# Second-layer matmuls of a mixture of experts, turned round: weights stationary, 512 token columns moving

**Profiler page.** How to read it: one execution, slowest core, us unless ns; L and a number is a source line. 1 busy time by engine, 2 the same in 40 slices (tenths; PEclk the granted TensorE clock), 3 DMA queues, 4 the chain that set the end, 5 groups by cost and what they waited for, 6 DMA issues and landing times.

```text
span 349.3 us, 5530 instructions; the slowest of 8 cores (341.0 to 349.3 us)
## 1 busy us (share of the span) xinstructions
PE 330.4 (95%) x2220; PEld 282.9 (81%) x2220; DVE 194.9 (56%) x474; ACT 183.1 (52%) x290; POOL 76.5 (22%) x80
## 2 busy tenths in 40 slices
PE   5899979898999999999799999999999999999996
PEld 3699879665655579998798989999977898999996
DVE  3264533688664155735247855555666776555554
ACT  2777620475656789366006735665405395365650
POOL 4475000236122059952013000000011110000000
PEclk9989965899999998589659989999999999899999
DMA  6992000000000000000000000000000000000001
GB/s 142 358 320 91 3 1 0 2 0 0 3 2 0 2 0 3 0 0 3 0 0 2 0 2 0 3 0 2 0 2 0 2 1 2 0 2 1 2 0 30
DMA packets 3433, 8.55 MB, mean 24 GB/s; under 512 B 448, under 2 KB 1744, under 8 KB 3152
## 3 DMA queue, kind: packets, MB, share of 16 engines
q1 hardware_dynamic: 3408, 8.20, 7.5%
HBM read 7.94 MB, written 0.26 MB: 23 GB/s over the span
## 4 chain that ended last, share of the span: by engine, by line
PE 89%; DVE 4%; ACT 2%; DMA 2%; issue 1%; SPq 1%; POOL 0%; DVEq 0%
PE psum L278 14%; PE psum L270 14%; PE psum L269 13%; PE psum L194 8%; PE psum L198 7%; PE psum L195 7%; PE psum L137 4%; PE psum L705 4%; PE psum L670 3%; PE psum L726 3%; DMA kept_L_w_raw<-in_L_w 2%; PE psum L290 1%; DVE X_s L452 1%; PE psum L1028 1%; PE psum L676 1%
## 5 line engine op out<-in xcount | busy, mean ns | idle before, releaser
L445 DVE TENSOR_TENSOR ffn_gl<-ffn_g,ffn_gh 128x1024 fp32r<-128x1024 f32 x48 | 60.0, 1251 | 79.2 <-ACT ffn_gh L339 79.1
L334 ACT ACTIVATE ffn_g<-psum,small_s 128x512 f32<-128x512 f32 x96 | 63.3, 686 | 72.1 <-PE psum L198 72.0
L270 PE MATMUL psum<-kept_L_w_low,ffn_gh 128*128 128x128 f32 x384 | 96.5, 291 | 0.0
L270 PEld LDWEIGHTS psum<-kept_L_w_low,ffn_gh 128*128 128x128 f32 x384 | 80.0, 208 | 1.5
L452 DVE SCALAR_TENSOR_TENSOR X_s<-psum,cw,X_s 128x128 f32<-128x128 f32 x160 | 45.4, 342 | 28.2 <-PE psum L278 27.8
L269 PE MATMUL psum<-high_L_w,ffn_gh 128*128 128x128 f32 x256 | 58.0, 272 | 0.0
L339 ACT ACTIVATE ffn_gh<-ffn_g 128x1024 fp32r<-128x1024 f32 x48 | 50.7, 1057 | 1.4
L269 PEld LDWEIGHTS psum<-high_L_w,ffn_gh 128*128 128x128 f32 x256 | 49.4, 193 | 1.4
L269 PE MATMUL psum<-kept_L_w_high,ffn_gh 128*128 128x128 f32 x128 | 37.4, 322 | 4.1 <-DVE X_s L452 4.1
L195 PE MATMUL psum<-xTh,kept_L_w_low 128*128 128x512 f32 x96 | 40.5, 422 | 0.0
L131 POOL TENSOR_TENSOR ln_rstd<-ln_ve,neg_half 128x2 f32<-128x2 f32 x12 | 8.7, 724 | 135.2 <-DVE ln_ve L100 135.2
(11 more groups left out here) (176 smaller groups left out, 480.7 us busy)
## 6 DMA issues: line engine op xcount, KB each, us to landing
kept_L_w_raw<-in_L_w SPq DMA_DIRECT2D x2, 2048.0 KB, 15.4
kept_L_w_raw<-in_L_w SPq DMA_DIRECT2D x8, 256.0 KB, 6.7
cos_sin<-in_cos_sin SPq DMA_DIRECT2D x1, 512.0 KB, 19.2
kept_L_proj_raw<-in_L_proj SPq DMA_DIRECT2D x1, 320.0 KB, 18.7
X_s<-in_X SPq DMA_DIRECT2D x1, 256.0 KB, 3.0
kept_L_qkvo_raw<-in_L_qkvo SPq DMA_DIRECT2D x1, 256.0 KB, 7.0
out<-X_s SPq DMA_DIRECT2D x2, 128.0 KB, 1.9
kept_L_router_raw<-in_L_router SPq DMA_DIRECT2D x1, 128.0 KB, 4.8
```

The source lines that it names most:

```text
L270: t.matmul(sums_of(s, j), tile(m.gh[s % RING][:, k, :], j), w.w2l[:, rows], start=False, stop=False, skip_group_check=True)
L334: a.activation(m.g[s % RING][:, k, :], H[n % HBANKS], ACT.Gelu, bias=w.b1[:, n:n + 1]).then_inc(sig["g_done"], 1)
L445: v.tensor_tensor(m.gl[s % RING][:, :, :], m.g[s % RING][:, :, :], f32(m.gh[s % RING][:, :, :]), ALU.subtract).then_inc(sig["gl"], 1)
```

**Timings so far.**

| | before |
|---|---|
| time, median of 3 runs | 348.35 us (348.32 to 352.52) |
| span of the profiled execution, slowest core | 349.3 us |
| PE busy | 330.4 us (95%), 2220 matmuls |
| PEld busy (weight loads, beside PE) | 282.9 us (81%) |
| DVE busy | 194.9 us (56%) |
| ACT busy | 183.1 us (52%) |
| POOL busy | 76.5 us (22%) |
| chain that ended last | PE 89%; L278 14%, L270 14%, L269 13% |
| layer-1 runs in the trace | about 184.8 to 255 us and 276.7 to 349 us |

**Task.**

```python
x = x + 0.5 * moe0(norm(x))      # 4 experts, 128 -> 512 -> 128
x = x + attention0(norm(x))
x = x + 0.5 * moe0(norm(x))
x = x + 0.5 * moe1(norm(x))      # 16 experts, 128 -> 256 -> 128
x = x + attention1(norm(x))
x = x + 0.5 * moe1(norm(x))

def moe(x):
    comb = weights of the two best experts, 0 elsewhere      # tokens x E
    h = gelu(x @ W1[e] + b1[e])                              # for every expert e
    y = h @ W2[e] + b2[e]
    return sum over e of y * comb[:, e]                      # moe1 adds its input as well
```

**Patch.** The second layer takes `W2` as the stationary operand and moves 512 tokens, six matmuls a step where there were 24. Its sums then have output features on the partitions and tokens in the columns, so a token's weight is no longer one number per partition. The combining weights are therefore copied 8 times (layer 1) or 32 times (layer 0) along the columns, transposed, and one DMA per expert spreads that expert's row from 8 (or 32) partitions of SBUF to all 128. Six slots hold such rows. VectorE computes (sum + b2) * row for 512 columns at once. In layer 1 GpSimd adds the terms of experts 1 to 13 to that of expert 0. TensorE transposes the terms back and adds them up in PSUM, and VectorE adds the result to `X` in two halves. The separate product for the second biases goes. The routing steps on VectorE come at other places of the loop, and VectorE's scaling comes ahead of its split in a step.

```diff
-        for k in range(PAIR):
-            rows = slice((n + k) * P, (n + k + 1) * P)
-            for j in range(CH):
-                t.matmul(sums_of(s, j), tile(m.gh[s % RING][:, k, :], j), w.w2h[:, rows], ...)
-                t.matmul(sums_of(s, j), tile(m.gh[s % RING][:, k, :], j), w.w2l[:, rows], ...)
+            for k in range(PAIR):
+                t.matmul(out[:, cols], w.w2h[:, rows[k]], m.gh[ring][:, k, cols], ...)
+                t.matmul(out[:, cols], w.w2l[:, rows[k]], m.gh[ring][:, k, cols], ...)
+            t.wait_ge(sig["gl"], run * steps + s + 1)
+            for k in range(PAIR):
+                ins = t.matmul(out[:, cols], w.w2h[:, rows[k]], m.gl[ring][:, k, cols], ...)
...
+    def turn_back(term, part, opens, closes):
+        for j in range(part * HT, (part + 1) * HT):
+            ins = t.matmul(tile(sums_bank(m, part), j), tile(term, j), m.ident[:, :], is_transpose=True, ...)
...
+def spread_rows(sp, m, w, sig, run, row_in, loaded):
+    E, copies = w.E, P // w.E
+    sp.wait_ge(sig["cwt_s"], run + 1)
+    for e in range(E):
+        if e >= ROW_SLOTS:
+            sp.wait_ge(sig["scaled"], run * (E - 1) + e - ROW_SLOTS + 1)
+        slot = e % ROW_SLOTS
+        row, into = m.cwt[e * copies:(e + 1) * copies, :], m.rows[slot][:, :]
+        row = bass.AP(row.tensor, row.offset, [row.ap[0], [0, E], row.ap[1]])
+        sp.dma_start(into, row).then_inc(row_in[slot], 16)
...
-        return v.scalar_tensor_tensor(x, sums, m.cw[:, j, e:e + 1], x, ALU.mult, ALU.add)
+        return v.scalar_tensor_tensor(out[:, cols], bank[:, cols], w.b2[:, e:e + 1], m.rows[e % ROW_SLOTS][:, cols], ALU.add, ALU.mult)
...
     def scale_expert(e):
+        v.wait_ge(row_in[e % ROW_SLOTS], 16 * w.row_uses(run, e))
         v.wait_ge(sig["y_step"], run * (steps - 1) + (e + 1) * plan.per_expert)
...
-        split_g(s)
         for e in plan.to_scale(s):
             scale_expert(e)
+        split_g(s)
...
 def ffn_pool(g, m, w, sig, run, beside):
+    for e in range(1, plan.summed + 1):
+        g.wait_ge(sig["scaled"], run * (E - 1) + e + 1)
+        g.tensor_tensor(m.total[:, :], m.total[:, :], m.term[e % TERM_SLOTS][:, :], ALU.add).then_inc(sig["summed"], 1)
```

More of the change, by code:

```diff
@@ L10 @@
 from contextlib import ExitStack
+from functools import partial
 import numpy as np
@@ L100, in variance, with after_halves @@
             self.v.tensor_scalar(self.m.ln_ve[:, tiles], self.m.ln_mv[:, tiles, 1], LN_EPS, None, ALU.add).then_inc(self.sig["stats"], 1)
+    def after_halves(self, add):
+        add(0)
+        self.stats(0)
+        self.stats(1)
+        self.aggregate(0)
+        add(1)
+        self.variance(0)
+        self.stats(2)
+        self.stats(3)
+        self.aggregate(1)
+        self.variance(1)
     def after(self, add):
@@ L164, with scaled_before, last_bank, sums_bank @@
 HBANKS, YBANKS = 4, 3
+ROW_SLOTS, TERM_SLOTS = 6, 3
 FFN_SIGNALS = (NORM_SIGNALS + "vstep logits shifted exped cw cwt cwt_s h_done g_done gh gl "
-               "y_step y_last scaled part b2_sum b2_added x_out")
+               "y_step y_last scaled scaled_last summed part turned_back x_out")
 class Plan:
     def __init__(self, E, HT):
-        self.per_expert = HT // PAIR
+        self.E, self.per_expert = E, HT // PAIR
         self.steps = E * self.per_expert
         deep = self.per_expert == 2
[L176 to L179, removed]
+        self.logits, self.turn = (2, 5) if deep else (0, 3)
+        self.biased, self.choice, self.weights = (2, 3, 4) if deep else (0, 0, 1)
+        self.summed = 0 if deep else E - 3
+        self.turned_early = E - 1 if deep else 1
     def to_scale(self, s):
-        return [e for e in range(self.steps // self.per_expert - 1)
-                if min(max(self.per_expert * (e + 1) + self.lag, self.scale), self.steps) == s]
+        if self.per_expert == 2:
+            return {6: [0], 7: [1]}.get(s, [])
+        return {4: [0], 5: [1, 2], 6: [3, 4]}.get(s, [s - 2] if s > 6 else [])
+    def scaled_before(self, s):
+        return sum(len(self.to_scale(u)) for u in range(s))
+def last_bank(m, w, part):
+    return (m.bank[4 + (w.E - 1) % YBANKS], m.bank[0])[part]
+def sums_bank(m, part):
+    return (m.bank[7], m.bank[1])[part]
 def ffn_tensor(t, m, w, sig, run):
@@ L230, in turn_weights @@
         for j in range(CH):
-            ins = t.transpose(tile(low[0:E, :], j), m.cw[:, j, 0:E], m.ident[:, :])
+            ins = t.transpose(tile(low, j), m.cw[:, j, :], m.ident[:, :])
         ins.then_inc(sig["cwt"], 1)
@@ L245, in first_layer, with second_layer @@
             product(H[n % HBANKS], w.w1h[:, cols], w.w1l[:, cols], between).then_inc(sig["h_done"], 1)
[L247 to L254, removed]
+    def second_layer(s):
+        e, n = s // plan.per_expert, s * PAIR
+        first, last = s % plan.per_expert == 0, s % plan.per_expert == plan.per_expert - 1
         if run == 0 and n % w.tiles_per_piece == 0:
@@ L259, in second_layer_high @@
             t.wait_ge(sig["scaled"], run * (E - 1) + e - YBANKS + 1)
[L260 to L264, removed]
-        for k in range(PAIR):
-            rows = slice((n + k) * P, (n + k + 1) * P)
-            for j in range(CH):
[L268 to L275, removed]
-            for k in range(PAIR):
-                rows = slice((n + k) * P, (n + k + 1) * P)
-                ins = t.matmul(sums_of(s, j), tile(m.gl[s % RING][:, k, :], j), w.w2h[:, rows], start=False, stop=last and k == PAIR - 1,
-                               skip_group_check=True)
+        ring = s % RING
+        rows = [slice((n + k) * P, (n + k + 1) * P) for k in range(PAIR)]
+        parts = [(Y[e % YBANKS], slice(0, S))]
+        if e == E - 1:
+            parts = [(last_bank(m, w, part), slice(part * HALF, (part + 1) * HALF)) for part in range(HALVES)]
+        for part, (out, cols) in enumerate(parts):
+            if s == steps - 1 and part == 1:
+                sums_before_last()
+            t.wait_ge(sig["gh"], run * steps + s + 1)
+            for k in range(PAIR):
+                t.matmul(out[:, cols], w.w2h[:, rows[k]], m.gh[ring][:, k, cols], start=first and k == 0, stop=False, skip_group_check=True)
+                t.matmul(out[:, cols], w.w2l[:, rows[k]], m.gh[ring][:, k, cols], start=False, stop=False, skip_group_check=True)
+            t.wait_ge(sig["gl"], run * steps + s + 1)
+            for k in range(PAIR):
+                ins = t.matmul(out[:, cols], w.w2h[:, rows[k]], m.gl[ring][:, k, cols], start=False, stop=last and k == PAIR - 1, skip_group_check=True)
             if s == steps - 1:
@@ L283, in second_layer_low, with sums_before_last, sums @@
             ins.then_inc(sig["y_step"], 1)
[L285 to L291, removed]
+    def turn_back(term, part, opens, closes):
+        for j in range(part * HT, (part + 1) * HT):
+            ins = t.matmul(tile(sums_bank(m, part), j), tile(term, j), m.ident[:, :], is_transpose=True, start=opens and j % HT == 0, stop=closes,
+                           skip_group_check=True)
+        return ins
+    def sums_before_last():
+        if plan.summed:
+            t.wait_ge(sig["summed"], (run + 1) * plan.summed)
+        for e in range(plan.turned_early):
+            t.wait_ge(sig["scaled"], run * (E - 1) + e + 1)
+            for part in range(HALVES):
+                turn_back(m.total if e == 0 else m.term[e % TERM_SLOTS], part, e == 0, False)
+    def sums():
+        for part in range(HALVES):
+            for e in range(max(plan.turned_early, plan.summed + 1), E - 1):
+                t.wait_ge(sig["scaled"], run * (E - 1) + e + 1)
+                turn_back(m.term[e % TERM_SLOTS], part, False, False)
+            t.wait_ge(sig["scaled_last"], run * HALVES + part + 1)
+            turn_back(m.term[(E - 1) % TERM_SLOTS], part, False, True).then_inc(sig["turned_back"], 1)
     norm_tensor(t, m, sig, run, xT)
@@ L303, in ffn_tensor @@
             turn_weights()
-        if s == plan.b2_sum:
-            second_biases()
         if s >= 2:
-            second_layer_high(s - 2)
-            second_layer_low(s - 2)
+            second_layer(s - 2)
     for s in range(steps - 2, steps):
-        second_layer_high(s)
-        second_layer_low(s)
-    t.wait_ge(sig["scaled"], (run + 1) * (E - 1))
+        second_layer(s)
+    sums()
 def ffn_scalar(a, m, w, sig, run, beside):
@@ L336, in ffn_scalar @@
             a.wait_ge(sig["cwt"], run + 1)
-            a.activation(m.cwt[0:E, :], low[0:E, :], ACT.Copy).then_inc(sig["cwt_s"], 1)
+            a.activation(m.cwt[:, :], low, ACT.Copy).then_inc(sig["cwt_s"], 1)
         a.wait_ge(sig["g_done"], (q + 1) * PAIR)
@@ L344, in ffn_scalar @@
         beside(s)
+def spread_rows(sp, m, w, sig, run, row_in, loaded):
[5 more added lines that the diff above has]
+        slot = e % ROW_SLOTS
+        loaded[slot] += 1
+        row, into = m.cwt[e * copies:(e + 1) * copies, :], m.rows[slot][:, :]
+        row = bass.AP(row.tensor, row.offset, [row.ap[0], [0, E], row.ap[1]])
```

(90 more changed lines are left out.)

**Estimate beforehand.** TensorE was taken to bound the mixtures: 348 us, less 67 us (42 layer 1, 21 layer 0, some 4 at half clock), plus 18 us (tails, loads, routing), gives 299 us, range 286 to 378 us.

**Outcome.** Run time went down by 10.2%.

The changed kernel takes 318.34 us (median of 4 runs, 313.97 to 326.29) where the kernel before takes 350.44 us on the same chip: the ratio is 0.898, 95% interval 0.8915 to 0.9045, or about 315 us. In some executions of either kernel one die is granted a lower clock than the other and the time is some per cent longer; ratios leave those out. The forecast was 299 us. The profiled page is that of core 0, which like core 1 had a mean clock of 0.87 to 0.88 where the other six had 0.93 to 0.95, so what follows is read from core 5 of both traces (342.2 us at a mean clock of 0.950 before, 305.1 us at 0.941 after).

What follows compares the result with a forecast made beforehand.

Steps and rivals of the forecast that it cites:

- the sum: Whole kernel: 348 us less 67 us saved in the mixtures plus 18 us of added costs gives 299 us.
- The main cause: Mixtures: TensorE bounds them; a layer-1 step falls from 4.0 to 2.8 us with twelve matmuls of 512 columns.
- the rows keep up: Layer 1: one 256 KB row, read from eight partitions, arrives every 2.8 us (94 GB/s); taken as the likelier case.
- the way to the other side: Layer 1: rows only every 5 us, 96 us where it lasts 70, kernel about 378 us; slower chance 0.39.
- the rival: Layer 1: sixteen rows at 5 us take 80 us after 13 us, kernel about 378 us; slower chance 0.39.
- 42 us less 4 us for two tails: Layer 1: 32 steps save 42 us; last scaling, transposes back and add cost 2 us at each end.
- 21 + 4 less 14 us: Layer 0: 21 us saved at full clock, some 4 us more at half clock, less tails, loads and routing.
- The 10 us that it set for loads and for routing hidden less well: Cost of 10 us for layer 0's loads and for routing that the shorter steps hide less well.
- the half clock: Layer 0's last two steps: 24 small matmuls take 5.1 us, six large ones about 2.8 us.
- off the path: Layer 1: ScalarE needs 2.4 us a step, just below TensorE's 2.8 us; GpSimd's sums were given no cost.

**Why the prediction was right, and where it was not.**

The forecast was 299 us, from 348 us, and faster. It was faster, by 10.2%: some 315 us, so 35 us of the 49 came. That the total missed by only 16 us is in part luck: on core 5 layer 1 brought 23 us less than the sum had for it, and layer 0 brought 10 us more.

**The main cause holds.** TensorE bounded the mixtures, and a matmul of 128 columns costs 0.11 us where one of 512 costs 0.23 us, so six wide ones replace 24 narrow ones at half the time. The trace after has the wide ones 0.23 us apart. With the second layer's matmuls alone cut back to 128 columns, and everything else of the change kept, the kernel took 342.25 us, a ratio of 0.975 to the kernel before, against 0.898 with the wide ones. So of the 10.2% the wide matmuls are worth 7.7 points, about 27 us, and the rest of the change 2.5 points, about 9 us, if ratios of two chips may be compared; both layer-1 runs went back to 74 and 76 us from 66 and 67.

**The step that missed is that the rows keep up.** The sum gave rows of combining weights no cost, and named them only as the way to the other side, at 5 us each. Both are off. From the sixth expert on a row came every 2.75 us on core 5, just the pace of TensorE's steps. But the first row was used 7.1 us after its DMA was issued and the next two came 4.6 and 3.9 us later, and TensorE, which may run only three experts ahead of the scaling, worked 1.61 of 5 us while it waited. In the first layer-1 run it waited 4.1 us for the first scaling, 0.8 us for a later one, and 3.7 us for low parts of the activations, which VectorE makes only after a scaling that itself waits for its row. The forecast's sum had none of these waits. With the eight copies of a row sixteen partitions apart, and the same bytes, packets and engines, the first row was used 4.6 us after its DMA was issued and the next 2.66 us later, and the kernel took 0.841 of the kernel before instead of 0.898: 5.7 points, 20 us. That is more than the 16 us by which the forecast was too low. The two ratios are of different chips, but on one and the same chip, with layer 1 at a clock of 0.81 on most cores of both kernels, the two layer-1 runs took 125 us with the strided source and 135 to 142 us without. What held up the rows was that their eight source partitions were neighbours. The loss differs by core: at the full clock the strided source saves 14 us of layer 1 on core 5, and cores 2, 4 and 6, which took 140 to 141 us there against 133.5 us, would gain 20 us by the 120 to 121 us that all eight cores have with it.

The Trainium skill's page "SBUF — State Buffer" (Door 1, the DMA port swizzle) puts eight neighbouring partitions behind two of sixteen ports; at its 27.2 GB/s a port that is 54 GB/s and, as an estimate, 4.8 us a row. The trace agrees for the first rows (57 GB/s from 170 to 175 us, 4.6 us from the first row to the second) and for the gain of the strided source, which by that rule reaches four ports; it does not for a queue of rows, which moved 94 to 96 GB/s. Rows in flight at once read from different partitions, which would let them overlap; no run here looked at one port alone.

**The size of the rival.** The forecast named one way to a slower kernel, 378 us: each of sixteen rows takes 5 us, 80 us in all. That was the price of the first rows only. The sixteen scalings took 42.6 us from first to last.

**Layer 1 was forecast too well, layer 0 too badly.** For layer 1 the sum had 42 us less 4 us for two tails; 15 us came on core 5, and 29 us with the strided source (58.4 and 61.5 us for the two runs), so some 14 us were the neighbouring source and some 9 us are left. With the strided source TensorE still waits 4.9 us in the first layer-1 run: 2.8 us for low parts of the activations, mostly behind a scaling whose row is late, 1.5 us for the first scaling, and 0.6 us for GpSimd's last sum. In the second run it is 4.6 us. These 9.5 us are about what is left.

For layer 0 the sum had 21 + 4 less 14 us, 11 us in all; 21 us came. The 10 us that it set for loads and for routing hidden less well were about right: TensorE waits 3.0 and 5.6 us for the copied combining weights in the two runs. What was overlooked is a wait of the kernel before: in each run TensorE stood 2.0 or 2.1 us for VectorE's bias add and scalings ahead of the last expert, and the end of the run then had a granted clock of 0.50 (1.2 GHz). The change has no bias product and no such wait, and the same stretch has 1.00 (2.4 GHz). The forecast had seen the half clock and taken it as given for the changed kernel too. As an estimate, the waits are 4.1 us in the two runs, and four steps of wide matmuls at the full clock (six at 0.23 us, 1.4 us) instead of the half clock that the sum supposed (2.8 us) are 5.6 us; together that is the missing 10 us.

With the second layer narrow again, but without the wait, the two runs of layer 0 were still 6.1 and 5.1 us shorter than before. Of the 5.1 us, 2.7 us lie between the end of the last expert but one and the norm (8.8 us instead of 11.4 us), where the clock was 1.00; the rest was not taken apart. No run took away the wait alone, so that the wait brought the half clock is argued from their order and not shown.

**ScalarE and GpSimd.** The sum left both off the path. For ScalarE that held: it needs 2.4 us a step. GpSimd's sums took 2.2 us each, within a step of 2.8 us, and where only one row a run was loaded the steps were set by TensorE. At the end of a layer-1 run GpSimd is on the path: the transposes back wait 0.3 to 0.6 us for its last sum, a small cost that the sum did not name.

**What to carry to other kernels.**

When a matmul of 128 columns costs half of one of 512 (0.11 us against 0.23 us here), make the moving side wide; but price what the other layout needs from its first use on, not only its rate: here rows that came every 2.75 us in the steady part had a start of 7 us. Look too at what stands behind a wait in an engine's program: VectorE's wait for a row also held up the split that TensorE needed. Spread the source of an SBUF-to-SBUF broadcast over distant partitions, and on enough of them for all engines: moving eight copies sixteen partitions apart was worth 20 us, more than half of what the whole change brought. And look at what an engine did just before its clock fell: where a wait of 2 us was gone, the half clock behind it was gone as well, though no run shows that the one caused the other.

**What the runs showed of the hardware.**

- One broadcast row of 256 KB, alone in flight, was used 7.1 us after its issue when read from eight neighbouring partitions. Strided by sixteen partitions, rows came 2.66 us apart, 98 GB/s over eight engines. Read from sixteen neighbours by sixteen engines, they came about 1.8 us apart, up to 146 GB/s.
- TensorE's granted clock in layer 1 was 1.00 on all eight cores before the change, with TensorE busy without a gap, and 1.00 on all eight with the second layer narrow again (core 0):

```profile
190.00:230.00 40.00, 40.00 (x301) 37.56 (x301) 20.65 (x23) 23.58 (x30) 23.96 (x13) 1.00 0.43 86
```

  With wide matmuls and rows that no longer hold it up it was 0.81 on all eight cores of the second chip, between its two levels of 0.50 (1.2 GHz) and 1.00 (2.4 GHz), and a step took 3.15 us:

```profile
186.00:206.00 20.00, 20.00 (x77) 16.65 (x77) 12.19 (x13) 15.68 (x20) 14.29 (x7) 0.81 0.63 94
```

  On the third chip, core 5 had 1.00 with wide matmuls and a strided source, with TensorE a little less busy:

```profile
181.00:209.00 28.00, 24.60 (x112) 19.59 (x111) 20.35 (x21) 20.05 (x26) 23.58 (x12) 1.00 0.45 105
```

  The other seven had 0.89 to 0.93 from 182 to 205 us. Both kernel and chip bear on it: on the second chip the kernel before had mean clocks of 0.91 to 0.96 over its span and the changed kernel 0.85 to 0.88 on most cores, while on the first chip the changed kernel had 0.92 to 0.96 on most. Whether it is the width of the moves stays open, as the narrow kernel was not run on the second chip. A step of 3.15 instead of 2.76 us over some 14 dense steps in each of two runs is about 11 us, an estimate. The Trainium skill's page "TensorE: Matmul & The Clock Gate" (Part 1, the HAM clock gate) tells of a peak-current limit that takes a whole die to 13/16 of 2.4 GHz. The 0.81 of these rows agrees with it, and by the 1.00 of eight cores with narrow matmuls, busy matmuls on all cores are not enough to bring it on.
